# State-space mixer with expert feed-forward: convolution taps moved from VectorE into TensorE's projection

## What was changed

The four taps become part of the weights: for tap k, `wtap[:, k]` is the xin part of `win` times the tap's weight of each output channel. TensorE then computes each convolved half by four accumulating matmuls on four shifted views of `xnT`, which has now a buffer for each parity with three leading columns: zeros at the head of a sequence, and the last three columns of the chunk before otherwise (ScalarE makes them from the same PSUM tile when it copies the even chunk). ScalarE evicts the sum with the bias. `xin`, its padding, the last tap on ScalarE and the six multiply-adds on VectorE are gone. The weights are loaded by one more broadcast DMA and four products at the start. All slots of what remains are as before.

```diff
-DVE_AT = dict(stat0=1, stat1=2, stat2=2, pad=3, conv0=14, conv1=14, conv2=14, dt0=27, dt1=45,
+DVE_AT = dict(stat0=1, stat1=2, stat2=2, dt0=27, dt1=45,
...
+        cw_b = sb("cw_b", [P, TAPS, NT * DT * H])
+        wtap = sb("wtap", [P, TAPS, NT * DT * H])
...
-        xnT = sb("xnT", [P, TOK])
-        xin = sb("xin", [P, NT, TOK + TAPS - 1])
+        xnT = sb("xnT", [P, 2, TAPS - 1 + TOK])
...
+            sp.dma_start(cw_b[:, :, :], cw.rearrange("(k c) -> k c", k=TAPS).partition_broadcast(P)).then_inc(s_w1, 16)
...
-            def last_tap(c, T, par):
-
-                if T == 0:
-                    nonneg(act, s_xc, 2 * c)
-                k = C_CW + TAPS * T + TAPS - 1
-                act.activation(cv[:, T, :], ps_ab[par][:, :], ACT.Identity, scale=chn[:, k:k + 1],
-                               bias=chn[:, C_CB + T:C_CB + T + 1]).then_inc(s_cva, 1)
+            def conv_out(c, T, par):
+
+                act.wait_ge(s_ta, 9 * c + 1 + T + 1)
+                act.activation(cv[:, T, :], ps_ab[par][:, :], ACT.Identity,
+                               bias=chn[:, C_CB + T:C_CB + T + 1]).then_inc(s_cv, 1)
...
                         if i == ACT_AT["xnT"]:
-                            a_copy(xnT[:, :], 0, ca, par, s_xnT)
-                        if i == ACT_AT["xin0"]:
-                            act.wait_ge(s_pad, ca + 1)
-                            a_copy(xin[:, 0, TAPS - 1:], 1, ca, par, s_xin)
-                            last_tap(ca, 0, par)
-                        if i == ACT_AT["xin1"]:
-                            a_copy(xin[:, 1, TAPS - 1:], 2, ca, par, s_xin)
-                            last_tap(ca, 1, par)
+                            act.wait_ge(s_ta, 9 * ca + 1)
+                            if par == 0:
+                                act.activation(xnT[:, 1, 0:TAPS - 1], ps_ab[par][:, TOK - TAPS + 1:], ACT.Copy)
+                            a_copy(xnT[:, par, TAPS - 1:], 0, ca, par, s_xnT)
+                        for T in range(NT):
+                            if i == ACT_AT[f"xin{T}"]:
+                                conv_out(ca, T, par)
...
+                shifted_in = [xnT[:, par, k:k + TOK] for k in range(TAPS)]
...
                 if i == PE_AT["in0"]:
                     pe.wait_ge(s_xnT, c + 1)
-                    project([win2[:, 0, :]], [xnT[:, :]], ps_ab[par])
+                    project([wtap2[:, k, 0, :] for k in range(TAPS)], shifted_in, ps_ab[par])
                 if i == PE_AT["in1"]:
-                    pe.wait_ge(s_cva, 2 * c + 1)
-                    project([win2[:, 1, :]], [xnT[:, :]], ps_ab[par])
+                    pe.wait_ge(s_cv, 2 * c + 1)
+                    project([wtap2[:, k, 1, :] for k in range(TAPS)], shifted_in, ps_ab[par])
...
-            def conv(c, k):
-
-                for T in range(NT):
-                    if k == 0:
-                        dve.wait_ge(s_cva, 2 * c + T + 1)
-                    else:
-                        dve.wait_ge(s_cv, 6 * c + 2 * k + T - 1)
-                    dve.scalar_tensor_tensor(out=cv[:, T, :], in0=xin[:, T, k:k + TOK],
-                                             scalar=chn[:, C_CW + TAPS * T + k:C_CW + TAPS * T + k + 1],
-                                             in1=cv[:, T, :], op0=ALU.mult, op1=ALU.add).then_inc(s_cv, 1)
...
+            for k in range(TAPS):
+                dve.tensor_tensor(wtap[:, k, :], cw_b[:, k, :],
+                                  win[:, 0:2 * DT, :].rearrange("p m h -> p (m h)"), ALU.mult)
```

More of the change, by code:

```diff
@@ L110, in channel, with build @@
     return i // DT, i % DT // NS, i % NS
-def build(nc, x, consts, chan, w_in, w_dt, a_log, w_r, b_r, w_1, b_1, w_2, b_2, out):
+def build(nc, x, consts, chan, w_in, cw, w_dt, a_log, w_r, b_r, w_1, b_1, w_2, b_2, out):
     n_chunks = x.shape[0] // TOK
@@ L226, in build @@
         s_xnT = sem("xnT_ready")
[L227 to L230, removed]
+        s_cv = sem("conv_ready")
         s_z = sem("z_ready")
@@ L270, in build @@
         R_STEPS = 18
-        SMALL = 5
+        SMALL = 6
         FFN = 6
@@ L564, in step @@
                             for T in range(NT):
-                                act.wait_ge(s_cv, 6 * ca + 5 + T)
+                                act.wait_ge(s_cv, 2 * ca + T + 1)
                                 act.activation(xc[:, par, T, :], cv[:, T, :], ACT.Silu).then_inc(s_xc, 1)
@@ L573, in step @@
                             act.wait_ge(s_ta, 9 * ca + 5 + 1)
-                            act.activation(xnT[0:64, :], ps_ab[par][0:64, :], ACT.Copy).then_inc(s_dtr, 1)
+                            act.activation(xnT[0:64, par, TAPS - 1:], ps_ab[par][0:64, :], ACT.Copy).then_inc(s_dtr, 1)
                         for T in range(NT):
@@ L615, in stage_a @@
                     pe.wait_ge(s_xnT, c + 1)
-                    project([win2[:, 0, :]], [xnT[:, :]], ps_ab[par])
+                    project([wtap2[:, k, 0, :] for k in range(TAPS)], shifted_in, ps_ab[par])
                 if i == PE_AT["in1"]:
-                    pe.wait_ge(s_cva, 2 * c + 1)
-                    project([win2[:, 1, :]], [xnT[:, :]], ps_ab[par])
+                    pe.wait_ge(s_cv, 2 * c + 1)
+                    project([wtap2[:, k, 1, :] for k in range(TAPS)], shifted_in, ps_ab[par])
                 if i == PE_AT["in2"]:
-                    pe.wait_ge(s_cva, 2 * c + 2)
-                    project([win2[:, 2, :]], [xnT[:, :]], ps_ab[par])
+                    pe.wait_ge(s_cv, 2 * c + 2)
+                    project([win2[:, 2, :]], [xnT[:, par, TAPS - 1:]], ps_ab[par])
                 if i == PE_AT["in3"]:
                     pe.wait_ge(s_z, 2 * c + 1)
-                    project([win2[:, 3, :]], [xnT[:, :]], ps_ab[par])
+                    project([win2[:, 3, :]], [xnT[:, par, TAPS - 1:]], ps_ab[par])
                 if i == PE_AT["dtr"]:
@@ L634, in stage_a @@
                     pe.wait_ge(s_dtr, c + 1)
-                    project([wdt2[:, 0, :]], [xnT[0:64, :]], ps_ab[par])
+                    project([wdt2[:, 0, :]], [xnT[0:64, par, TAPS - 1:]], ps_ab[par])
                 if i == PE_AT["dt1"]:
                     pe.wait_ge(s_spa, 8 * c + 1)
-                    project([wdt2[:, 1, :]], [xnT[0:64, :]], ps_ab[par])
+                    project([wdt2[:, 1, :]], [xnT[0:64, par, TAPS - 1:]], ps_ab[par])
                 if i == PE_AT["b"]:
@@ L726, in _ @@
             win2 = win[:, :, :].rearrange("p (m e) h -> p m (e h)", m=4)
+            wtap2 = wtap[:, :, :].rearrange("p k (t c) -> p k t c", t=NT)
             wbc2 = wbc[:, :, :, :, :].rearrange("p b t n h -> p b t (n h)")
@@ L904, in stage_a @@
                         stats(xt, st6, mv, var, neg_m, s_st, c, k)
[L905 to L915, removed]
                 for T in range(NT):
@@ L976, in _ @@
             dve.tensor_tensor(win[:, :, :], win_c[:, :].unsqueeze(2).to_broadcast([P, 4 * DT, H]),
-                              head_of_in.unsqueeze(1).to_broadcast([P, 4 * DT, H]), ALU.mult)
+                              head_of_in.unsqueeze(1).to_broadcast([P, 4 * DT, H]), ALU.mult).then_inc(s_half, 1)
+            dve.memset(xnT[:, 0, 0:TAPS - 1], 0.0)
+            dve.wait_ge(s_half, 2)
+            for k in range(TAPS):
+                dve.tensor_tensor(wtap[:, k, :], cw_b[:, k, :],
+                                  win[:, 0:2 * DT, :].rearrange("p m h -> p (m h)"), ALU.mult)
             for T in range(NT):
@@ L1039 @@
         "w_in_in": np.ascontiguousarray(L0_attn_W_in).reshape(P, 4 * DT),
+        "conv_w_in": np.transpose(np.asarray(L0_attn_conv_w), (2, 1, 0)).reshape(-1),
         "w_dt_in": np.ascontiguousarray(np.transpose(np.asarray(L0_attn_W_dt)[:, 0, :], (1, 0))).reshape(-1),
```

## The computation

```python
xz = einsum('blhd,hde->blhe', xh, W_in)          # per head 16 -> 64
xin, z = xz[..., :di], xz[..., di:]              # di = 32
xp = pad(xin, 3 zeros ahead of each sequence)
conv = conv_b
for j in range(4):
    conv = conv + conv_w[:, :, j] * xp[:, j:j + l]
xc = silu(conv)
dtr, Bm, Cm = split(einsum('blhd,hde->blhe', xc, W_xp))
dt = softplus(dtr @ W_dt + b_dt)
# per token: h = exp(dt*A)*h + dt*B*xc ;  y = h . C
y = (y + Dp * xc) * silu(z);  x = x + y @ W_out
x = x + experts(layernorm(x))                    # router picks 2 of 8
```

## The kernel as it stood

| what | value |
|---|---|
| median time, 3 runs | 753.4 us |
| profiled execution: own time / span | 755.93 / 754.1 us |
| VectorE (DVE) busy | 643.6 us, 85% |
| TensorE (PE) busy | 537.7 us, 71% |
| ScalarE (ACT) busy | 461.4 us, 61% |
| GpSimd (POOL) busy | 399.6 us, 53% |
| VectorE busy in 0 to 34 us | 8.57 us of 34 |
| VectorE busy in 200 to 280 us | 79.52 us of 80 |
| VectorE busy in 440 to 520 us | 79.56 us of 80 |
| mean granted TensorE clock, share of full speed | 0.873 |

### One profiled run, no edit

One profiled execution on the slowest core, in us unless ns is written; L12 is line 12 of the kernel. 1 busy time (PEld: TensorE's weight loads), 2 busy tenths in 40 slices (PEclk: granted clock), 3 DMA queues, 4 the chain that ended last, 5 costly groups with the idle time before them and its releaser, 6 DMA issues. The chain is left out here.

```text
span 754.1 us, 9582 instructions
## 1 busy us (share of the span) xinstructions
PE 537.7 (71%) x2320; PEld 265.8 (35%) x2320; DVE 643.6 (85%) x1002; ACT 461.4 (61%) x906; POOL 399.6 (53%) x356
## 2 busy tenths in 40 slices
PE   3624742498787778788859877777777884797597
PEld 1101100234352334335433444243432443254454
DVE  3118898999999999999799999999999998998211
ACT  3524833487659775777549765976678664375154
POOL 1014576546674667456564667456745676466100
PEclk9999555689989998799988998999879997699589
DMA  5089899879995999598967998699959998791000
GB/s 147 28 219 239 215 270 287 198 190 239 254 245 152 289 250 246 159 252 255 242 167 197 255 272 239 161 256 260 254 149 250 254 266 214 209 237 31 0 1 15
DMA packets 93674, 151.99 MB, mean 202 GB/s; under 512 B 9886, under 2 KB 23478, under 8 KB 93622
## 3 DMA queue, kind: packets, MB, share of 16 engines
q1 hardware_dynamic: 89926, 149.62, 75.5%
q10 hardware_dynamic: 3696, 1.84, 1.2%
HBM read 140.93 MB, written 10.49 MB: 201 GB/s over the span
## 5 line engine op out<-in xcount | busy, mean ns | idle before, releaser
L395 POOL TENSOR_TENSOR prod<-state,cmat 128x512 f32<-128x512 f32 x256 | 335.6, 1312 | 235.1 <-DVE state L760 234.4
L454 ACT ACTIVATE dt_rows<-dt_rows,neg_a 128x512 f32<-128x512 f32 x256 | 179.9, 721 | 60.5 <-DMA dt_rows<-spread 55.6
L741 DVE TENSOR_TENSOR ps_dr<-dx_rows,ps_ab 128x512 f32<-128x512 f32 x256 | 173.5, 678 | 13.6 <-DMA dx_rows<-spread 7.3
L760 DVE TENSOR_TENSOR_SCAN state<-dt_rows,carry,ps_dr 128x512 f32<-128x512 f32 x128 | 162.3, 1268 | 0.0
L760 DVE TENSOR_TENSOR_SCAN state<-dt_rows,ps_dr 128x512 f32<-128x512 f32 x128 | 154.7, 1209 | 0.1
L597 PE MATMUL ps_y<-prod,cst 128*32 128x512 f32 x512 | 91.1, 722 | 72.0 <-POOL prod L395 72.0
L654 PE MATMUL ps_c<-xn2T,w 128*128 128x512 f32 x224 | 127.8, 654 | 12.6 <-ACT hid L497 12.3
L673 PE MATMUL ps_c<-w,hid 128*128 128x128 f32 x896 | 125.7, 292 | 1.4 <-ACT hid L497 1.4
L673 PEld LDWEIGHTS ps_c<-w,hid 128*128 128x128 f32 x896 | 114.9, 202 | 26.8 <-issue 23.6
L497 ACT ACTIVATE hid<-ps_c,b 128x512 f32<-128x512 f32 x112 | 77.0, 687 | 30.6 <-PE ps_c L654 30.3
L603 PE MATMUL ps_ab<-xnT,win 128*128 128x512 f32 x64 | 46.4, 815 | 17.3 <-ACT cv L472 14.6
(11 more groups left out here) (102 smaller groups left out, 593.0 us busy)
## 6 DMA issues: line engine op xcount, KB each, us to landing
dt_rows<-spread SPq DMA_DIRECT2D x256, 256.0 KB, 4.7
dx_rows<-spread SPq DMA_DIRECT2D x256, 256.0 KB, 5.1
spread<-val SPq DMA_DIRECT2D x32, 256.0 KB, 4.3
xres<-x_in SPq DMA_DIRECT2D x8, 256.0 KB, 5.1
block_out<-acc SPq DMA_DIRECT2D x8, 256.0 KB, 4.9
xt<-x_in ACTq DMA_DIRECT2D x7, 256.0 KB, 6.4
w<-w_in SPq DMA_DIRECT2D x1, 1024.0 KB
xt<-x_in SPq DMA_DIRECT2D x1, 256.0 KB, 2.9
```

Source lines behind the costliest of these rows:

```text
L395: pool.tensor_tensor(prod[:, n_mod(i), :], state[:, n_mod(i), :], cmat[:, par, :], ALU.mult).then_inc(s_pr, 1)
L454: act.activation(dt_rows[:, i % AHEAD, :], dt_rows[:, i % AHEAD, :], ACT.Exp, scale=neg_a[:, d:d + 1]).then_inc(s_de, 1)
L741: dve.tensor_tensor(ps_dr[i % DRB][:, :], dx_rows[:, i % AHEAD, :], ps_ab[par][:, :], ALU.mult).then_inc(s_dr, 1)
L760: dve.tensor_tensor_scan(state[:, n_mod(i), :], dt_rows[:, i % AHEAD, :], ps_dr[i % DRB][:, :], initial, ALU.mult, ALU.add).then_inc(s_h, 1)
```

## A guess before measuring

VectorE was taken to set the pace before, the router logits to bind after the change. +12 (six steps), +7 and +3 (start) and +4 (chunk 1's step) summed to +26: 778 us, between 758 and 793.

## On the chip

New time over old: 1.028, so slower.

The changed kernel takes 774.3 us (median of 4 runs, 770.9 to 777.6) against 753.2 us for the kernel before (4 runs, 751.8 to 755.9). The ratio is 1.028, 95% interval 1.022 to 1.033: slower. The profiled execution of the changed kernel was the fastest of its four, 770.88 us with a span of 769.1, and that of the kernel before the slowest of its own, 755.9 us. So the traces show 15 us of difference where the medians show 21.

What follows compares the result with a forecast made beforehand.

Steps and rivals of the forecast that it cites:

- VectorE sets the pace before, and up to 33 us could be won: From about 60 us on VectorE bounds the kernel; removing taps of 7 chunks could win about 33 us, little expected to arrive.
- The router's logits bind, six steps, +12 us: In six steps with projection and router, the router ends 4.1 us later, so VectorE's read of its logits delays: +12 us.
- The forecast of 2.1 us for each: In each of the six steps VectorE reads the router logits 2.1 us later than before, despite 4.7 us less work.
- The eviction order of ScalarE as the mechanism: The second layer norm, which the logits need, follows both convolution evictions in ScalarE's order; each now waits for four matmuls.
- Four matmuls take 3.6 us: Four accumulated projections on TensorE take about 3.6 us against 1.02 for one: 2.6 more, twice per chunk.
- +7 for the first chunk's chain: At the start, one serial chain with TensorE slow: +9 if wholly slow, taken as +7 us as part may run faster.
- +3 for the tap weights: At the start, another broadcast load and four products for the tap weights add about 3 us.
- 7.2 for each as an upper case: At the start, with TensorE slow, four projections take 7.2 us against 2.07 for one: +5.1, twice.
- The step in which chunk 1 is projected and no router runs yet, +4: Convolution chain grows about 4 to 9 us against 4.7 saved; VectorE already waits at the softplus chain: +4 us.

## Review

### Why the prediction was right, and which terms were off

The main cause. Four f32 matmuls in place of one make each of the two convolution blocks last 3.7 us instead of 1.1. ScalarE waits for each block in program order, and what it issues behind them (the second layer norm and with it the router, the decays, the softplus) comes late. VectorE, which had been the busy engine, now waits for that: 40.3 us at the router logits in six steps, which is more than the 28 us (6 x 4.7) of tap work it was relieved of there. Two runs show it from both sides. With VectorE's old tap work put back as dead work, which waits for no other engine, the kernel took 772.1 us, no more than the 774.3 without it: with four matmuls to a block, the work saved in itself was worth nothing that shows beyond the runs' spread of 7 to 8 us. With one tap matmul per half instead of four, and nothing else different, it took 739.7 us: the extra matmuls are the 34.5 us between this and the changed kernel. In the kernel before, with its taps left on VectorE, four matmuls in place of one brought 783.1 us, 8.8 more than the changed kernel: there the taps themselves waited for the evictions.

Point by point (the six steps are those that have both a projection and a router; the start is the time from the launch to VectorE's skip piece, the product with `Dp`, in the first of them):

- VectorE sets the pace before, and up to 33 us could be won. Right: it was 99% busy in the middle, and the change took 34.6 us of work from it. The upper bound was never reached; even with one matmul per half the kernel came down by only 12.5 us, from 752.2 to 739.7.
- The router's logits bind, six steps, +12 us. The sum was nearly right: the six steps grew from 485.4 to 499.3 us, 13.9. That it came so close is partly luck. The forecast of 2.1 us for each was an average that no step kept: from the skip piece to the logits they grew by 4.3, 4.2, 1.2, 2.3, -0.4 and 1.4 us. In the third, fifth and sixth step the chain from the first projection to the end of the router grew by 3.3 us, not 4.1, because the kernel before ran one of its four single projections there in 1.9 us instead of 1.1 (granted clock 0.52 to 0.54), and the new one ran both z blocks in 1.1. In the first, second and fourth of the six the first tap block ran partly slow (4.6, 4.7 and 4.3 us, granted clock 0.78, 0.76 and 0.84). The prediction had no such slow blocks in these steps.
- The eviction order of ScalarE as the mechanism. Right but too narrow. I had named only the router behind the two evictions. When the logits were read four half slots later, that wait fell by 31.7 us in the six steps, but 21.4 came back at the decays and the softplus, and the kernel took 766.0 us, 8 less. The whole tail of ScalarE's order is late, not one reader.
- Four matmuls take 3.6 us. Right where TensorE ran fast throughout: 3.60 to 3.70.
- The start, +7 for the first chunk's chain and +3 for the tap weights. The chain is the term that was mis-sized. The weights were right: the copy of the first transposed chunk began 3.35 us later (10.62 to 13.97). The chain grew far less: from there to ScalarE's table load for the silu it took 14.9 us, against 13.1 before, +1.9 instead of +7. TensorE became fast inside the first block of matmuls, which took 5.4 us and the second 3.7, where I had 7.2 for each as an upper case; and it stayed fast for the two z blocks, 1.1 us each in place of 2.1.
- The step in which chunk 1 is projected and no router runs yet, +4. Too high, and of the other sign in the profiled pair: from the first scan to the end of the start (the same mark) it took 86.3 us, against 88.8 before. VectorE waited 8.1 us for decays, but did not do its 4.7 us of taps, and its wait for the next chunk's input fell from 8.05 to 5.50 us as the first scan came later. The kernel that reads the logits later has the same code up to there, and took 90.3 us. Start and this step together, where 14 had been forecast, gave +2.2 us in the one profile and +8.8 in the other.

So the forecast of +26 us in all was 5 too high by the medians (+21). In the profiled pair (+15.0) it was 11 too high: 12 too high up to the first mark (14 forecast, 2.2 measured), 2 too low in the six steps, and 1 for the tail, which got shorter. How the start fell out in the runs without a trace is not known. The direction was as forecast and the loss in the six steps nearly so; the loss at the start was not.

### What to carry to other kernels

Work taken off the busiest engine pays only as far as the next thing that engine waits for: before moving it, find the first piece behind it that reads another engine's result, and measure that piece's slack (here 2.0 us, where 4.7 were to be won). Moving the work to a less busy engine can make just that chain longer, and an in-order engine between them (here ScalarE, 59% busy) hands the delay to all that it issues later. One run tells it: put the saved work back as dead work, and if the time does not rise, that work was not what set the pace (here 772.1 us with it, 774.3 without).

### What the runs showed of the hardware

TensorE speeds up in the middle of a burst. The first block of tap matmuls of the changed kernel, which follows a short transpose and an idle start, in the timeline (weight loads and matmuls):

```profile
14.62 5.41 PE L599 MATMUL ps_ab<-xnT,wtap 128*128 128x512 f32 x8 [0.75 <-ACT xnT L458]
...
16.49 0.34 PEld L599 LDWEIGHTS ps_ab<-xnT,wtap 128*128 128x128 f32 x1 [0.52 <-issue]
17.34 0.34 PEld L599 LDWEIGHTS ps_ab<-xnT,wtap 128*128 128x128 f32 x1 [0.52 <-issue]
...
18.58 0.19 PEld L599 LDWEIGHTS ps_ab<-xnT,wtap 128*128 128x128 f32 x1 [0.24 <-issue]
19.01 0.19 PEld L599 LDWEIGHTS ps_ab<-xnT,wtap 128*128 128x128 f32 x1 [0.24 <-issue]
...
20.80 3.70 PE L599 MATMUL ps_ab<-xnT,wtap 128*128 128x512 f32 x8 [0.78 <-ACT cv L469]
```

The loads come 0.85 us apart, then 0.43: half rate, then full rate. In the kernel before the single projections of the first chunk, with pauses between them, never got there: its four blocks took 2.07 or 2.08 us each (the earlier trace rows has the first). The Trainium skill, "TensorE: Matmul & The Clock Gate", Part 1, says that the array's default is a throttled 1.2 GHz and that activity releases it to 2.4. The spacing agrees with these two levels. The granted clock does not show it here: it reads 1.00, the upper level, through the slow part of this burst as through the fast (fields: stretch, its length, busy us and instructions of TensorE, its weight loads, VectorE, ScalarE and GpSimd, granted clock, DMA share, GB/s):

```profile
14.60:18.10 3.50, 3.48 (x4) 1.51 (x5) 0.00 (x0) 0.00 (x0) 0.00 (x0) 1.00 0.02 4
18.10:20.10 2.00, 1.93 (x5) 0.57 (x3) 0.00 (x0) 0.04 (x1) 0.00 (x0) 1.00 0.00 0
```

In the middle of the kernel it does. In the kernel before, over a last z block that took 1.91 us, it reads 0.54, near the lower level; in the changed one, over a first tap block of 4.74 us, it reads 0.76, between the two levels:

```profile
312.00:314.20 2.20, 2.20 (x6) 0.70 (x4) 2.20 (x4) 1.48 (x4) 0.00 (x0) 0.54 0.40 89
```

```profile
230.80:235.60 4.80, 4.80 (x14) 1.91 (x16) 4.68 (x15) 0.00 (x0) 1.99 (x2) 0.76 0.83 217
```

At this kernel's start the durations of the records are therefore the safer reading.
